# Graph attention of a four-layer tower: one long scan per chunk in place of many short ones, and one-hot tiles made three turns ahead

### What is the reference?

```python
h = (x_flat @ W_gat).reshape(M, HEADS, NUM_EXPERTS)
src = concatenate([edge_index[0], loops]); dst = concatenate([edge_index[1], loops])
a_src = (h * att_src).sum(-1); a_dst = (h * att_dst).sum(-1)
e = leaky_relu(a_src[src] + a_dst[dst], negative_slope=0.2)
e_max = segment_max(e, dst, num_segments=M)
ee = exp(e - e_max[dst])
denom = segment_sum(ee, dst, num_segments=M)
alpha = ee / (denom[dst] + 1e-16)
agg = segment_sum(h[src] * alpha[:, :, None], dst, num_segments=M)
```

### What was edited?

`vals`, `r`, `e` and the other tiles get a 65th column ahead of the 64 of each head. It holds the last value of the chunk before, with a factor that makes a scan start anew there, so that one scan runs over all heads (4 x 65 elements for the own score and for the maximum) and one over all heads and values (4 x 5 x 65 = 1300 elements), in place of 4, 4 and 20. The four products of gathered values and weights become one. ScalarE now spreads the factors (`kept`, `fence`), takes the exponents of the ratios into the wide tile `ratio`, and copies sums and maxima into the layout of the states, which VectorE wrote itself before. The one-hot tiles are made three turns ahead in place of two, in four buffers in place of three, with eight in place of six buffers of their input. The gathers are the same 36 per chunk, in three buffers, which come free by the new semaphore `summed`.

```diff
-            GB, LR, HB, LEAD = 3, 6, 3, 2
+            GB, LR, HB, LEAD = 3, 8, 4, 3
...
-            fence = sb("fence", [P, RUN])
...
-            vals = sb("vals", [P, HD, EX, RUN])
-            st = sb("st", [P, 2, RUN, HD, EX + 2])
+            SLOTS, HF = RUN + 1, EX + 1
+            kept = sb("kept", [P, 2, HD, SLOTS])
+            fence = sb("fence", [P, 2, HD, SLOTS])
+            own_score = sb("own_score", [P, 2, HD, SLOTS])
+            e = sb("e", [P, HD, SLOTS])
+            a = sb("a", [P, HD, SLOTS])
+            m = sb("m", [P, 2, HD, SLOTS])
+            r = sb("r", [P, HD, SLOTS])
+            ratio = sb("ratio", [P, HD, HF, SLOTS])
+            vals = sb("vals", [P, HD, HF, SLOTS])
+            scanned = sb("scanned", [P, 2, HD, HF, SLOTS])
+            st = sb("st", [P, RUN, HD, EX + 2])
...
-                    ahead = lambda c: min(PICKS * (c + 1) + LR - 1, TURNS)
+                    ahead = lambda c: min(PICKS * (c + 1) + LR + 4, TURNS)
...
-                            p.wait_ge(st_ready, c - GB + 1)
+                            p.wait_ge(summed, c - GB + 1)
...
+                    def borders_of(c):
+                        now = slice(c * RUN, (c + 1) * RUN)
+                        each = lambda x: x[:, now].unsqueeze(1).broadcast_to([P, HD, RUN])
+                        act.activation(kept[:, c % 2, :, 1:SLOTS], each(keep), ACT.Copy)
+                        act.activation(fence[:, c % 2, :, 1:SLOTS], each(flag), ACT.Copy, scale=NEG).then_inc(borders, 1)
+
+                    def exponents(c):
+                        act.wait_ge(em, c + 1)
+                        act.activation(ratio[:], r[:].unsqueeze(2).broadcast_to([P, HD, HF, SLOTS]), ACT.Exp).then_inc(ee_ready, 1)
+                        act.activation(vals[:, :, EX, 1:SLOTS], e[:, :, 1:SLOTS], ACT.Exp).then_inc(ee_ready, 1)
+
+                    def states(c):
+                        act.wait_ge(summed, c + 1)
+                        if c >= 1:
+                            act.wait_ge(state_sent[(c - 1) % 2], 16 * ((c + 1) // 2))
+                        by_head = st[:].rearrange("p j h f -> p h f j")
+                        act.activation(by_head[:, :, 0:HF, :], scanned[:, c % 2, :, :, 1:SLOTS], ACT.Copy)
+                        act.activation(by_head[:, :, HF, :], m[:, c % 2, :, 1:SLOTS], ACT.Copy).then_inc(st_ready, 1)
...
-                            act.wait_ge(em, c + 1)
-                            act.activation(r[:], r[:], ACT.Exp).then_inc(ee_ready, 1)
-                            act.activation(e[:], e[:], ACT.Exp).then_inc(ee_ready, 1)
-                        for n in range(PICKS * (c + 1) + LEAD, min(PICKS * (c + 2) + LEAD, TURNS)):
+                            exponents(c)
+                        if c + 1 < CHUNKS_E and c >= 0:
+                            borders_of(c + 1)
+                        for i, n in enumerate(range(PICKS * (c + 1) + LEAD, min(PICKS * (c + 2) + LEAD, TURNS))):
+                            if i == 3 and c >= 0:
+                                states(c)
                             hot_far(n)
+                    states(CHUNKS_E - 1)
...
+                    for k in range(2):
+                        v.memset(kept[:, k, :, 0:1], 0.0)
+                        v.memset(fence[:, k, :, 0:1], NEG)
+                    v.memset(r[:, :, 0:1], NEG)
+                    v.memset(e[:, :, 0:1], NEG)
+                    q.link(v.memset(vals[:, :, :, 0:1], 0.0))
                     mask_of(0)
                     for i in range(PICKS):
                         choose(0, i)
                     own_scores(0)
+                    mask_of(1)
+                    choose(1, 0)
...
-                        q.link(v.tensor_scalar(fence[:], flag[:, now], NEG, None, ALU.mult))
+                        along = lambda x: x.rearrange("p h j -> p (h j)")
                         if c == 0:
                             v.wait_ge(first_in, 16)
                         v.wait_ge(gathered[c % GB], 16 * ASKED * (c // GB + 1))
-                        q.link(v.tensor_tensor(a[:], gn[:, :, 20:24].rearrange("p j h -> p h j"), each(flag), ALU.mult))
-                        for h in range(HD):
-                            before = g0[:, 20 + h:21 + h] if c == 0 else own_score[:, was, h, RUN - 1:RUN]
-                            last = v.tensor_tensor_scan(own_k[:, h, :], keep[:, now], a[:, h, :], before, ALU.mult, ALU.add)
-                        q.link(last)
-                        q.link(v.tensor_tensor(e[:], own_k, gn[:, :, 16:20].rearrange("p j h -> p h j"), ALU.add))
-                        q.link(v.scalar_tensor_tensor(e[:], e[:], 0.2, e[:], ALU.mult, ALU.max))
-                        for h in range(HD):
-                            before = NEG if c == 0 else m[:, was, h, RUN:RUN + 1]
-                            last = v.tensor_tensor_scan(mk[:, h, 1:RUN + 1], fence[:], e[:, h, :], before, ALU.add, ALU.max)
-                        q.link(last)
-                        q.link(v.tensor_copy(mk[:, :, 0:1], mk[:, :, 1:2] if c == 0 else m[:, was, :, RUN:RUN + 1]))
-                        q.link(v.tensor_tensor(r[:], mk[:, :, 0:RUN], mk[:, :, 1:RUN + 1], ALU.subtract))
-                        q.link(v.tensor_tensor(r[:], r[:], each(keep), ALU.mult))
-                        v.tensor_tensor(e[:], e[:], mk[:, :, 1:RUN + 1], ALU.subtract).then_inc(em, 1)
+                        v.tensor_copy(a[:, :, 0], g0[:, 20:24] if c == 0 else own_score[:, was, :, RUN])
+                        if c > 0:
+                            v.tensor_copy(e[:, :, 0], m[:, was, :, RUN])
+                        q.link(v.tensor_tensor(a[:, :, 1:SLOTS], gn[:, :, 20:24].rearrange("p j h -> p h j"), each(flag), ALU.mult))
+                        v.wait_ge(borders, c + 1)
+                        q.link(v.tensor_tensor_scan(along(own_k), along(kept[:, k]), along(a[:]), 0.0, ALU.mult, ALU.add))
+                        q.link(v.tensor_tensor(e[:, :, 1:SLOTS], own_k[:, :, 1:SLOTS], gn[:, :, 16:20].rearrange("p j h -> p h j"), ALU.add))
+                        q.link(v.scalar_tensor_tensor(e[:, :, 1:SLOTS], e[:, :, 1:SLOTS], 0.2, e[:, :, 1:SLOTS], ALU.mult, ALU.max))
+                        if c >= 2:
+                            v.wait_ge(st_ready, c - 1)
+                        q.link(v.tensor_tensor_scan(along(mk), along(fence[:, k]), along(e[:]), NEG, ALU.add, ALU.max))
+                        v.tensor_tensor(e[:, :, 1:SLOTS], e[:, :, 1:SLOTS], mk[:, :, 1:SLOTS], ALU.subtract)
+                        q.link(v.tensor_tensor(r[:, :, 1:SLOTS], mk[:, :, 0:RUN], mk[:, :, 1:SLOTS], ALU.subtract))
+                        v.tensor_tensor(r[:, :, 1:SLOTS], r[:, :, 1:SLOTS], fence[:, k, :, 1:SLOTS], ALU.add).then_inc(em, 1)
                         if c + 1 < CHUNKS_E:
-                            mask_of(c + 1)
-                            choose(c + 1, 0)
+                            choose(c + 1, 1)
+                        if c > 0:
+                            v.tensor_copy(vals[:, :, :, 0], scanned[:, was, :, :, RUN])
                         v.wait_ge(ee_ready, 2 * c + 2)
-                        q.link(v.tensor_tensor(r[:], r[:], each(keep), ALU.mult))
-                        for h in range(HD):
-                            last = v.tensor_tensor(vals[:, h], gn[:, :, h * EX:(h + 1) * EX].rearrange("p j f -> p f j"),
-                                                   e[:, h, :].unsqueeze(1).broadcast_to([P, EX, RUN]), ALU.mult)
-                        q.link(last)
-                        if c >= 2:
-                            v.wait_ge(state_sent[k], 16 * (c // 2))
-                        for h in range(HD):
-                            for f in range(EX + 1):
-                                new = vals[:, h, f, :] if f < EX else e[:, h, :]
-                                before = 0.0 if c == 0 else st[:, was, RUN - 1, h, f:f + 1]
-                                last = v.tensor_tensor_scan(sk[:, :, h, f], r[:, h, :], new, before, ALU.mult, ALU.add)
-                        q.link(last)
-                        q.link(v.tensor_copy(sk[:, :, :, EX + 1], mk[:, :, 1:RUN + 1].rearrange("p h j -> p j h")))
-                        v.sem_inc(st_ready, 1)
+                        weights = vals[:, :, EX:HF, 1:SLOTS].broadcast_to([P, HD, EX, RUN])
+                        q.link(v.tensor_tensor(vals[:, :, 0:EX, 1:SLOTS], gn[:, :, 0:HD * EX].rearrange("p j (h f) -> p h f j", f=EX), weights, ALU.mult))
+                        q.link(v.tensor_tensor_scan(sk.rearrange("p h f j -> p (h f j)"), ratio[:].rearrange("p h f j -> p (h f j)"), vals[:].rearrange("p h f j -> p (h f j)"), 0.0, ALU.mult, ALU.add))
+                        v.sem_inc(summed, 1)
...
-                            for i in range(1, PICKS):
+                            for i in range(2, PICKS):
                                 choose(c + 1, i)
                             own_scores(c + 1)
-                    v.tensor_copy(t3[:, 0], sk[:, RUN - 1, :, 0:EX + 1])
```

(19 more changed lines are left out.)

### What did one profiled run look like?

How to read it: one execution, slowest core, us unless ns; L and a number is a source line. 1 busy time by engine, 2 the same in 40 slices (tenths; PEclk the granted TensorE clock), 3 DMA queues, 4 the chain that set the end, 5 groups by cost and what they waited for, 6 DMA issues and landing times. The chain is left out here.

```text
span 10048.4 us, 187067 instructions
## 1 busy us (share of the span) xinstructions
PE 8145.5 (81%) x76884; PEld 4885.9 (49%) x76884; DVE 7005.4 (70%) x10524; ACT 4663.9 (46%) x10721; POOL 5541.9 (55%) x5545
## 2 busy tenths in 40 slices
PE   4899899999999998477788888887767688888837
PEld 2666566656666665222222222223332577777732
DVE  7898888740000677678999999995454578888852
ACT  5333444444444434233677877784333333333322
POOL 0077777777777000174566666676243077777740
PEclk7999899989998999588899999997667589999966
DMA  5000100010001000100000000000100022222210
GB/s 182 22 24 25 58 27 25 26 38 23 23 23 37 31 24 4 35 2 1 3 2 2 2 2 2 2 2 1 1 1 1 13 44 45 51 45 45 46 51 9
DMA packets 275177, 251.33 MB, mean 25 GB/s; under 512 B 204433, under 2 KB 258449, under 8 KB 268628
## 3 DMA queue, kind: packets, MB, share of 16 engines
q1 hardware_dynamic: 97012, 219.26, 6.7%
q0 software_dynamic: 177312, 20.11, 3.4%
HBM read 178.16 MB, written 60.82 MB: 24 GB/s over the span
## 5 line engine op out<-in xcount | busy, mean ns | idle before, releaser
L2507 POOL DMA_INDIRECT sorted<-by_row_rows,r_pos x2112 | 2086.7, 988 | 2170.6 <-ACT e_xt L1354 1096.2
L2661 POOL DMA_INDIRECT sorted<-r_rows,r_pos x2112 | 2142.8, 1015 | 1153.2 <-issue 642.7
L2180 DVE TENSOR_TENSOR a_top<-bank,a_k 128x2048 f32<-128x2048 f32 x896 | 1972.5, 2278 | 8.5 <-ACT a_qs L2235 6.9
L2960 PE MATMUL bank<-g_parts,g_hot 128*128 128x256 bf16 x11088 | 1326.2, 286 | 250.0 <-issue 136.1
L2943 POOL DMA_INDIRECT g_g<-table,g_el x1188 | 1169.9, 985 | 362.3 <-issue 362.3
L2960 PEld LDWEIGHTS bank<-g_parts,g_hot 128*128 128x128 bf16 x11088 | 1133.0, 103 | 443.0 <-issue 144.1
L2382 PE MATMUL bank<-a_top,sc_pick_row 128*32 128x512 f32 x7168 | 953.2, 616 | 307.0 <-DVE a_top L2180 291.4
L2622 DVE TENSOR_TENSOR_SCAN r_work<-r_hit,r_base 128x528 f32<-128x528 bf16 (+4 forms) x1028 | 1072.8, 1044 | 33.6
L615 PE MATMUL bank<-f_space,f_proj 128*128 128x512 f32 x2048 | 988.3, 610 | 90.7 <-ACT f_space L752 82.5
L847 DVE TENSOR_TENSOR f_qa<-f_qa,bank 128x512 f32<-128x512 f32 x128 | 82.2, 684 | 1354.5 <-PE bank L624 1141.1
L2228 ACT ACTIVATE a_over<-a_k,a_qs 128x64 f32<-128x64 f32 x4096 | 1021.4, 337 | 0.0
(11 more groups left out here) (587 smaller groups left out, 11825.1 us busy)
## 6 DMA issues: line engine op xcount, KB each, us to landing
f_wm<-folded SPq DMA_DIRECT2D x16, 4608.0 KB
sorted<-r_rows,r_pos POOLq DMA_INDIRECT x2112
sorted<-by_row_rows,r_pos POOLq DMA_INDIRECT x2112, 2.1
g_near<-near SPq DMA_DIRECT2D x231, 128.0 KB
states<-g_st SPq DMA_DIRECT2D x33, 768.0 KB, 4.0
g_g<-table,g_el POOLq DMA_INDIRECT x1188
fp_raw<-t_modes SPq DMA_DIRECT2D x4, 2304.0 KB, 15.4
folded<-fp_turned SPq DMA_DIRECT2D x16, 576.0 KB, 9.3
```

Of the source, the lines that this page charges most:

```text
L2180: v.tensor_tensor(top[:, n % RD].rearrange("p q (h s) -> p q h s", s=S), q, kk, ALU.max).then_inc(top_done, 1)
L2507: p.indirect_dma_start(out=self.dst, out_offset=bass.IndirectOffsetOnAxis(ap=self.idx[:, k:k + 1], axis=0), in_=self.rows[:, k, :], in_off ...
L2661: p.indirect_dma_start(out=self.dst, out_offset=bass.IndirectOffsetOnAxis(ap=self.pos[:, at:at + 1], axis=0), in_=self.rows[:, part % 2, a ...
L2960: last = pe.matmul(out, hot[:, n % HB, k, j * P:(j + 1) * P], parts[:, k, s].rearrange("p f i -> p (f i)"), start=(k == 0 and s == 0), sto ...
```

### How long did it take before?

| | us |
|---|---|
| time, median of 3 executions | 10052.76 (10040.54 to 10055.69) |
| span of the profiled execution | 10048.4 |
| picking and attention of the graph, about 8057 to 9637 of the span: | 1580 |
| PE busy in it (matmuls) | 1326.2 |
| VectorE busy in it | 1300.9 |
| ScalarE busy in it | 588.0 |
| GpSimd busy in it (1184 gathers) | 1162.0 |

### Faster or slower?

Run time went up by 0.59%.

| | before | after |
|---|---|---|
| median, us | 10049.92 (4 executions) | 10110.39 (4 executions) |
| ratio after to before | | 1.0059, 95% interval 1.0045 to 1.0072 |
| span of the profiled execution, us | 10048.4 | 10100.3 |
| first gather of the stage starts, us | 8048.0 | 8059.2 |
| last gather starts, us | 9578.7 | 9668.5 |

The change costs 60 us by the medians (45 to 72 by the interval).

The account below looks back on a forecast made before the run. VectorE bounds the stage before, GpSimd's held gathers after, at 49 us per chunk: 2.6 us times 32 chunks is 83 us later, less 40 us at the end, about 42 us slower, so 10094 us, range 10055 to 10122.

Parts of the forecast that it names:

- GpSimd as a floor just below VectorE: In this stage, VectorE sets the end at 47.4 us per chunk; GpSimd's gathers are a floor only 1 us below.
- VectorE's relief of 4 to 5 us per chunk: VectorE's merged product and scan, about 2.7 us each, copied maxima and shorter first part save 4 to 5 us per chunk.
- The holds: Merged product and scan hold GpSimd's gathers about 1.8 and 1.5 us; all holds rise from 1.4 to 4 us per chunk.
- The end of the stage: After the last gather about 20 us remain instead of 58, some 40 us less with unchanged gathers.
- The rival, that the gathers would miss the long instructions: The gathers' phase misses VectorE's merged instructions, holds stay as they are, 10013 us; chance of faster 0.11.

### Why was the prediction right?

The main cause of the measured outcome: the gathers on GpSimd set the pace of the stage, and two merged VectorE instructions, the product of 2.70 us and the scan of 2.87 us, each hold one gather in a chunk until they end. The 1188 gathers took 1609.3 us from first to last in place of 1530.7. With both instructions split again and the rest of the change kept, they took 1520.5 us and the kernel 10009.3 us, against 10110.4 for the change and 10049.9 before.

- **GpSimd as a floor just below VectorE: right.** The forecast took GpSimd's gathers to be only 1 us per chunk faster than VectorE. Before, VectorE handed out states every 47.4 us (7.1 of them waits for TensorE's picks), and the gathers took 46.4. After, the gathers take 48.8, and VectorE waits 6.8 us of them.
- **VectorE's relief of 4 to 5 us per chunk: right, though one of its terms was too low.** VectorE's busy time in the stage fell from 1311.9 to 1172.1 us, 4.2 us per chunk. Its waits for TensorE's picks fell from 235.2 to 198.7 us, 1.1 more, so without its waits for gathers a chunk would be 48.8 - 6.8 = 42.0 us. The product came as forecast (2.70 us against 2.7). The scan took 2.87 us; the 2.7 forecast for it does not follow from the scan of 484 elements in 1.23 us on which it was based, which gives 3.3 us for 1300 in proportion, and 2.9 us if the 0.36 us of a scan of 64 is taken with it.
- **The holds: right in all, with the two sizes the other way round.** Forecast were 1.8 us for the product, 1.5 for the scan and 4 us per chunk for all holds. Over all chunks the product held a gather 1.58 us on average and the scan 1.67; in all, 48.8 less 36 times 1.25 is 3.8 us, where it was 1.4. With the scan run twice a third hold of 1.66 us came, and the gathers took 57.7 us longer, although VectorE waited for them 58.8 us longer than it already did. A sum of 2.86 us with one input left a gather at 0.95 us.
- **The end of the stage: right.** Forecast were 40 us less behind the last gather. From the last gather to the next stage 63.7 us became 25.2, 38.5 less. With 78.6 us more of gathers (83 were forecast) that is 40.1 us more within the stage, where 83 less 40 gives 43 (the forecast wrote 42).
- **The rival, that the gathers would miss the long instructions, did not come about.** Without a hold a gather comes every 1.25 us, and both instructions are longer than that; in all 32 chunks each of them held one.

The total came out 60 us slower where 42 was forecast. The stage accounts for 40 of it, as forecast; no step of the forecast had the other 20, and it is the width of the stated range that covers them.

What is not settled is this rest of the 60 us. In the profiled pair 11.2 us lie ahead of the stage, whose first gather starts at 8059.2 us in place of 8048.0; the code there is the same. In the profiles of the four kernels that split, doubled or added an instruction, with that same code ahead, it started between 8032.1 and 8053.9 us, so it varies by more than that from one profile to the next. Behind the stage the two differ by less than 1 us. The remaining 9 us are the difference between the medians and the profiled pair (60.5 against 51.9 us). Whether a part of the rest belongs to the change was not tried; nothing in the stage shows it.

The Trainium skill, GPSIMD Engine Reference, Specifications, says that VectorE and GpSimd contend for SBUF when a VectorE instruction has two SBUF inputs. The traces agree: gathers were held for the rest of such an instruction, 1.91 us in the chunk shown under the product, and indirect DMAs beside a product of 2.28 us with one input in PSUM took 1.11 us at most.

### What carries over to other kernels?

Before merging VectorE instructions, look at what GpSimd does meanwhile: if it issues gathers without a rest, the price of an instruction with two SBUF inputs is not only its own time but what it holds of a gather, and an instruction longer than the gathers' spacing (1.25 us here) is all but sure to hold one: both merged ones did in all 32 chunks. Where two engines run nearly level, as 47.4 and 46.4 us per chunk here, relief of one is worth at most that gap per chunk, and the floor itself can move. The same change with the two instructions left short gained 40 us, so such merges are best tried one at a time.

### What did the runs show of the hardware?

A gather of 0.94 us is held only if it is at one point, about 0.2 us after its start, while a VectorE instruction with two SBUF inputs runs. All 64 gathers that the merged product and scan held ended 0.73 to 0.76 us after the instruction did, and 0.94 less 0.74 is 0.2. Of the 1002 gathers of the changed kernel that met no such instruction at that point, none took more than 1.06 us. The scan of 65 elements took 269 ns and that of 1300 took 2866 ns, so (2866 - 269) / 1235 is 2.1 ns per element, and twenty short ones cost 3.79 us against 2.87 us in the timeline: merging them saved VectorE less than 1 us per chunk, less than the 1.67 us that it cost GpSimd. In the kernel before, where the twenty scans of 64 elements wrote straight into the layout of the states, they took 4.99 us, so a part of VectorE's relief comes from the layout and not from the merging.
